# Wide tiles for the later columns and waves of combinations at the start, in an eight-core Strassen-Winograd kernel

### What does this kernel compute?

```python
# x: (8, 2048, 2048) f32; Wa, Wx: (2048, 2048); 8 experts of rank 64
xn = layernorm(x)
r = sigmoid(xn @ Wa.T + ba)
i = sigmoid(xn @ Wx.T + bx)
a = exp(-8 * softplus(-Lam) * r)
u = sqrt(1 - a**2) * (i * xn)
h[t] = a[t] * h[t-1] + u[t]                     # along the sequence
probs = softmax(xn @ Wr.T + br)
e, w = argmax(probs), max(probs)                # per token
ffn = w * ((xn @ A[e].T) @ B[e].T) / 64
out = x + h + ffn
```

### What does the change do?

Two parts.

First, the start. T1 and T2 of the first chunk are no longer made on TensorE (four matmuls by plus or minus the identity into PSUM, and from there split) but by one DVE subtraction each in SBUF; T3 and X3 stay on TensorE, with 64 of the 128 matmuls at L730. The centring of every third tile goes from DVE to POOL, which reads a copy of the mean in SBUF; the low parts of T1 and T2 are made by POOL. The list is ordered in waves: products P1 and P2 come in between, then T1, then T2, then T3 and X3 together; for the experts' units of the first chunk P5 (which reads T1) stands ahead of P6 (which reads T2).

Second, the later columns. A step `s` reads its four tiles with two DMAs instead of four, centres them in one DVE operation of 128x1024 and scales them in another, instead of eight operations of 128x256; T1 and T3 come from one operation of 128x512. The splits go in four pieces of up to two tiles instead of seven of one, through two staging buffers of two tiles instead of three of one. There are more steps of the list between an operation and the wait for it. The scale now stays in PSUM bank 2 through the building, and the products P2, P5 and P3 of the units 0 to 15 share bank 3, where P2 had bank 2 for itself. The loads for the later columns' statistics are one per about 0.86 items of the list and start one item after unit 0, in place of two per item.

```diff
@@ -59,15 +59,15 @@
 SOURCE = {"P1": "A11", "P2": "A12", "P6": "S2", "P5": "S1", "P7": "S3",
           "P3": "S4", "P4": "A22"}
 XD, WB, YB0 = 16, 6, 7
-MADE = {"T1": (5, (("B12", 1), (0, -1))), "T3": (2, ((6, 1), ("B12", -1))),
-        "T2": (1, ((2, 1), (0, 1))), "X3": (3, ((4, 1), (1, -1)))}
+EORD = (("P5", "P6", "P7", "P3", "P4"), ("P6", "P5", "P7", "P3", "P4"))
+MADE = {"T3": (2, 1, 0), "X3": (3, 4, 1)}
 
 
 def items():
 
     out = [(0, u, n) for n in ("P1", "P2") for u in EU]
     for c in range(2):
-        out += [(c, u, n) for n in ("P6", "P5", "P7", "P3", "P4") for u in EU]
+        out += [(c, u, n) for n in EORD[c] for u in EU]
         out += [(c, 0, "P1"), (c, 0, "P2")]
         for u in range(UNITS):
...
 
 ROLE = roles()
 GATED = [(0, 0), (0, 1), (1, 0), (1, 1), (0, 2), (0, 3), (1, 2), (1, 3)]
-SPLITS = ((0, 0), (6, 3), (5, 0), (1, 3), (2, 1), (4, 2), (3, 3))
+SPLITS = ((0, (0, 4)), (3, (6,)), (0, (5, 3)), (2, (2, 1)))
 
 
 def extras():
...
+    q = AT[0, 1, "P1"]
     for n in range(32):
-        put(after, q + n // 2, "later load", n)
-        put(after, q + n // 2 + 1, "later sum", n)
-    for hh, q in ((0, AT[0, 2, "P4"]), (1, AT[0, 8, "P7"])):
+        put(before, q + n * 6 // 7, "later load", n)
+        put(after, q + n * 6 // 7 + 1, "later sum", n)
+    put(after, q + 28, "roots")
+    for hh, q in ((0, q + 29), (1, q + 79)):
         put(after, q, "diagonals", hh)
-        put(before, q + 1, "spread", hh)
-        put(after, q + 2, "land", 8 * hh, (0, 1, 2, 3))
-    for s in range(16):
-        q = (AT[0, 2, "P4"] if s < 8 else AT[0, 8, "P7"]) + 3 + 6 * (s % 8)
-        for k in range(6):
-            put(after, q + k, "build", s, k)
-        if s % 8 < 7:
-            put(after, q + 4, "land", s + 1, (0,))
-            put(after, q + 6, "land", s + 1, (1, 2))
-            put(after, q + 7, "land", s + 1, (3,))
-        for k, m in ((1, 0), (2, 1), (3, 2), (4, 3), (5, 4), (5, 5), (6, 6)):
-            put(after, q + k + 1, "keep", s, m)
-        put(after, q + 6, "build", s, 6)
+        put(before, q + 1, "spread", hh, 0)
+        put(before, q + 2, "spread", hh, 1)
+        put(before, q + 3, "land", 8 * hh)
+        for kt in range(8):
+            r, s = q + 5 + 6 * kt, 8 * hh + kt
+            for k in range(4):
+                put(after, r + k, "build", s, k)
+            put(before, r + 2, "keep", s, 0)
+            put(before, r + 2, "keep", s, 1)
+            put(before, r + 4, "keep", s, 2)
+            put(before, r + 4, "keep", s, 3)
+            if kt < 7:
+                put(before, r + 4, "land", s + 1)
     last = UNITS - 1
     for name, parts in (("P1", ((0, 0),)), ("P2", ((4, 0),)), ("P6", ((1, 0), (1, 1))),
                         ("P5", ((5, 0),)), ("H1", ((0, 1), (5, 1))), ("P7", ((2, 0), (2, 1))),
...
         for name in ("A21", "A22"):
             add(("load", 0, u, name))
-    add(("mean", 0))
+    for n in range(XD):
+        add(("mean", 0, n))
+    add(("mean out", 0))
     for n in range(XD):
         add(("centre", 0, n))
+        add(("mean", 1, n))
+    add(("mean out", 1))
     add(("scale", 0))
-    add(("mean", 1))
+    add(("prep", 0))
     for kt in range(8):
         add(("norm", 0, kt))
+        add(("split", 0, kt))
     for n in range(XD):
         add(("centre", 1, n))
-    add(("prep", 0))
-    for kt in range(8, 16):
-        add(("norm", 0, kt))
+    add(("product", 0))
     add(("prep", 1))
+    add(("product", 1))
+    for kt in range(8):
+        add(("norm", 0, kt + 8))
+        add(("split", 4, kt))
     add(("scale", 1))
-    add(("norm", 1, 0))
-    add(("norm", 1, 8))
-    item(0, False, False)
     add(("prep", 2))
-    item(1, False, False)
-    for kt in range(9):
-        if kt < 7:
-            add(("norm", 1, kt + 1))
-            add(("norm", 1, kt + 9))
-        for name, k in (("T1", kt), ("T2", kt - 1), ("T3", kt), ("X3", kt - 1)):
-            if 0 <= k < 8:
-                add(("made", name, k))
-        if kt == 2:
+    add(("product", 2))
+    for kt in range(8):
+        add(("norm", 1, kt))
+        add(("T1", kt))
+        add(("split", 5, kt))
+        if kt == 3:
+            add(("combine", 4))
             add(("prep", 3))
-        if kt == 4:
-            add(("combine", 4))
-        if kt == 6:
+            add(("post", 0))
+        if kt == 5:
             add(("combine", 5))
             add(("prep", 4))
-    item(2, False)
-    for q in range(3, NP):
+            add(("post", 1))
+    add(("product", 3))
+    add(("post", 2))
+    add(("product", 4))
+    for kt in range(8):
+        add(("norm", 1, kt + 8))
+        add(("T2", kt))
+        add(("split", 1, kt))
+        if kt == 2:
+            add(("prep", 5))
+            add(("post", 3))
+        if kt == 4:
+            add(("combine", 6))
+            add(("prep", 6))
+    add(("product", 5))
+    add(("post", 4))
+    add(("combine", 7))
+    for kt in range(8):
+        add(("made", "T3", kt))
+        add(("made", "X3", kt))
+        add(("split", 6, kt))
+        if kt == 1:
+            add(("prep", 7))
+        if kt == 4:
+            add(("prep", 8))
+    add(("post", 5))
+    for q in range(6, NP):
         item(q)
     return steps
 
@@ -275,8 +300,8 @@
...
     wb = [w[:] for w in wf] + [aux[:], btb[:].bitcast(F32)]
     auxh = [half(aux, o) for o in range(2)]
     T = [half(pa, i) for i in range(5)]
-    BMT, BRT = T[0], T[1]
-    DIAG = [[pa[:, 1024 + 512 * w + 128 * i:1152 + 512 * w + 128 * i] for i in range(4)]
+    BMT = T[0]
+    DIAG = [[pa[:, 512 + 512 * w + 128 * i:640 + 512 * w + 128 * i] for i in range(4)]
             for w in range(2)]
-    LT = [pa[:, 1024 + 256 * i:1280 + 256 * i] for i in range(4)]
-    PAIR = [pa[:, 2048 + 256 * i:2304 + 256 * i].bitcast(F16) for i in range(3)]
+    LT = [pa[:, 512 + 256 * i:768 + 256 * i] for i in range(4)]
+    PAIR = [pa[:, 1536 + 512 * i:2048 + 512 * i].bitcast(F16).rearrange(
+        "p (s w n) -> p s w n", s=2, w=2) for i in range(2)]
     sign16 = T[4].bitcast(BF16)
     SIGN = {1: sign16[:, 256:384], -1: sign16[:, 384:512]}
     MB, VB, TMPB = (4, 6), (5, 7), (4, 6, 5)
...
             q.wait_ge(hg_in[i % NR][i])
-            if kb == 0 and c == 0 and hp in (1, 4):
-                q.wait_ge(dve_x["spread", hp // 4], act_x["spread", hp // 4])
             for o in range(2):
                 bh = btb[:, o * 1024 + kb * 128:o * 1024 + kb * 128 + 128]
                 bl = btb[:, o * 1024 + 512 + kb * 128:o * 1024 + 512 + kb * 128 + 128]
@@ -665,12 +713,10 @@
                     return None
                 if name == "P1":
                     return act_r["sig", 0, 16 + u, 2]
-                return dve_r["add", 0, 15, "P2" if u == -2 else "P3"]
+                return dve_x["n", 15] if u == -2 else dve_r["add", 0, 15, "P3"]
             if name == "P1":
                 return act_r["sig", c, u - 2, 2] if u > 1 else act_r["copy", c, u - 2, "P4"]
-            if name == "P2":
-                return dve_r["add", c, u - 1, "P2"] if u else dve_r["add", c, -2, "P3"]
-            return dve_r["add", c, u - 1, "P3"]
+            return dve_r["add", c, u - 1, "P3"] if name == "P2" else dve_r["add", c, u, "P2"]
 
         def product(i):
             c, u, name = ITEMS[i]
...
             odd = u % 2
-            other = (B_, B_, C_) if u >= 0 else (B_ + odd, ) * 3
+            other = C_ if u >= 0 else 2 + odd
             b, start, stop = {"P1": (odd, True, False), "P6": (odd, False, False),
                               "P7": (odd, False, False), "P4": (odd, False, True),
-                              "P2": (other[0], True, True), "P5": (other[2], True, False),
-                              "P3": (other[2], False, True)}[name]
+                              "P2": (other, True, True), "P5": (other, True, False),
+                              "P3": (other, False, True)}[name]
             j = XCOMBO[name]
             q.wait_ge(*weight_of(i))
             free = bank_before(c, u, name)
@@ -701,13 +747,12 @@
...
                 mm.then_inc(pe_made.up(name, kt), 1)
                 earlier_made[made % 3] = split_of(0, j, kt)
                 made += 1
             elif k == "spread":
-                hh = a[0]
+                hh, w = a
                 q.wait_ge(dve_x["diagonals", hh], cst_in["ones"])
-                for w in range(2):
-                    q.wait_ge(dve_r["y", 0, 3 * hh, w])
-                    for i in range(4):
-                        mm = tensor.matmul(bank[YB[w]][:, ks(i)], ones[:], DIAG[w][i],
-                                           start=True, stop=True, skip_group_check=True)
-                mm.then_inc(pe_spread.up(hh), 1)
+                if w:
+                    q.wait_ge(act_x["spread", hh])
+                else:
+                    q.wait_ge(dve_x["n", 7] if hh else dve_r["add", 0, -2, "P3"])
+                for i in range(4):
+                    mm = tensor.matmul(bank[SCB][:, ks(i)], ones[:], DIAG[w][i],
```

(154 more changed lines are left out.)

157 lines of the change are left out of this document (71 added, 86 removed).

### Where does the old version spend its time?

One profiled execution on the slowest core, in us unless ns is written; L12 is line 12 of the kernel. 1 busy time (PEld: TensorE's weight loads), 2 busy tenths in 40 slices (PEclk: granted clock), 3 DMA queues, 4 the chain that ended last, 5 costly groups with the idle time before them and its releaser, 6 DMA issues.

```text
span 1788.2 us, 23620 instructions; the slowest of 8 cores (1772.0 to 1788.2 us)
## 1 busy us (share of the span) xinstructions
PE 1633.8 (91%) x7424; PEld 737.2 (41%) x7424; DVE 1014.4 (57%) x1148; ACT 710.6 (40%) x1016; POOL 783.0 (44%) x448
## 2 busy tenths in 40 slices
PE   8868998879877979999899799999999999999997
PEld 3323453334333334444344345544444444444443
DVE  3562333858557484858676454355646464655645
ACT  3552234253433435343444222444353434353442
POOL 0633351435555363646555343543434353534441
PEclk9988998999998998999999899999999999999999
DMA  9001036543535443453536960332333323233332
GB/s 271 17 1 55 17 113 170 146 154 107 145 112 140 125 134 90 138 158 112 147 125 178 300 216 9 110 130 99 131 110 109 119 93 119 83 118 95 107 107 71
DMA packets 110107, 213.61 MB, mean 119 GB/s; under 512 B 11040, under 2 KB 52384, under 8 KB 108192
## 3 DMA queue, kind: packets, MB, share of 16 engines
q1 hardware_dynamic: 104624, 207.72, 38.6%
q10 hardware_dynamic: 5360, 4.37, 0.7%
HBM read 176.40 MB, written 35.65 MB: 119 GB/s over the span
## 4 chain that ended last, share of the span: by engine, by line
PE 56%; DVE 15%; issue 9%; DMA 9%; ACT 5%; POOL 3%; SPq 2%; DVEq 1%; ACTq 0%; POOLq 0%
PE pb L694 46%; PE pb L641 5%; DMA xd<-pa 4%; POOL ring L1328 2%; DMA pa<-xT 2%; DVE pa L1149 2%; DMA pa<-x 2%; PE pb L708 2%; DVE ch L1039 1%; DVE wf L1126 1%; ACT ring L977 1%; DVE pa L1160 1%; DVE ch L1050 1%; DVE ch L1064 1%; PE pb L730 1%
## 5 line engine op out<-in xcount | busy, mean ns | idle before, releaser
L694 PE MATMUL pb<-xs,ring 128*128 128x512 f16 x6048 | 1341.2, 383 | 66.5 <-DVE ch L1007 26.0
L694 PEld LDWEIGHTS pb<-xs,ring 128*128 128x128 bf16 x6048 | 595.0, 99 | 797.6 <-issue 106.8
L1328 POOL TENSOR_TENSOR ring<-wf,ring 128x1024 bf16<-128x1024 f32 x244 | 564.3, 2315 | 741.5 <-ACT ring L977 716.7
L977 ACT ACTIVATE ring<-wf 128x1024 bf16<-128x1024 f32 x244 | 254.7, 1047 | 210.3 <-DVE wf L1136 73.6
L1007 DVE TENSOR_TENSOR ch<-ch,pb 128x512 f32<-128x512 f32 x96 | 65.6, 683 | 309.4 <-PE pb L694 230.9
L641 PE MATMUL pb<-ring,btb 128*128 128x512 bf16 x768 | 183.9, 391 | 26.3 <-DMA ring<-hgd 26.2
L802 ACT ACTIVATE ch<-pb 128x512 f32<-128x512 f32 x104 | 61.3, 589 | 213.6 <-PE pb L694 213.6
L1328 POOL TENSOR_TENSOR pa<-pa 128x256 f16<-128x256 f32 x112 | 108.6, 975 | 80.8 <-ACT pa L870 80.8
L641 PEld LDWEIGHTS pb<-ring,btb 128*128 128x128 bf16 x768 | 76.3, 100 | 124.2 <-issue 39.5
L870 ACT ACTIVATE pa<-pa 128x256 f16<-128x256 f32 x112 | 44.9, 409 | 171.7 <-DMA xd<-pa 94.1
L1039 DVE SCALAR_TENSOR_TENSOR ch<-ch 128x512 f32<-128x512 f32 x64 | 55.1, 861 | 73.7 <-ACT ch L777 73.7
(11 more groups left out here) (108 smaller groups left out, 1001.3 us busy)
## 6 DMA issues: line engine op xcount, KB each, us to landing
wf<-wu SPq DMA_DIRECT2D x142, 512.0 KB, 4.8
ring<-hgd SPq DMA_DIRECT2D x64, 512.0 KB, 5.3
out<-ch SPq DMA_DIRECT2D x64, 256.0 KB, 2.8
ch<-xT SPq DMA_DIRECT2D x62, 256.0 KB, 6.7
xd<-pa SPq DMA_DIRECT2D x112, 128.0 KB, 4.0
xs<-xd SPq DMA_DIRECT2D x14, 1024.0 KB, 16.4
aux<-btu SPq DMA_DIRECT2D x32, 256.0 KB, 5.5
pa<-x SPq DMA_DIRECT2D x32, 256.0 KB, 7.4
```

The source lines that it names most:

```text
L694: mm = tensor.matmul(bank[b][:], w[:, ks(kt)], xc(j, kt, lo_x), start=(start and kt == 0 and n == 0), stop=(stop and kt == 7 and n == 2), ...
L977: scalar.activation(hilo(i)[0], wb[ROLE[c, u][SOURCE[name]]], AF.Copy).then_inc(act_w.up("hi", i), 1)
L1328: pool.tensor_tensor(dst, src, hi, ALU.subtract).then_inc(mark.up(*key_of), 1)
```

### How fast was the old version?

| | |
|---|---|
| three runs, us | 1789.69, 2013.88, 2023.47 (median 2013.88) |
| profiled execution, its own time | 1789.69 us |
| its span, slowest core (core 3) | 1788.2 us |
| spans of the 8 cores | 1772.0 to 1788.2 us, granted clock 0.963 to 0.969 |
| busy, core 3 | PE 1633.8, DVE 1014.4, POOL 783.0, ACT 710.6 us |

### What was predicted before the run?

TensorE was taken to bound the kernel, 1633.8 of 1788.2 us busy. The sum was 1789 - 25 (start) - 40 (idle time) - 10 (clock) + 5 (shared bank) = about 1719 us; predicted 1720 us, 8 times in 10 between 1675 and 1785.

### What happened to the run time?

New time over old: 0.9628, so faster.

The changed kernel took 1722.61 us in the median of four runs (1719.82, 1721.48, 1723.73, 1879.62). The ratio to the kernel before is 0.9628, 95% interval [0.9596, 0.9661]: 3.7% faster, some 66 us. The ratio leaves out executions in which the cores of a die ran at a lower clock, which is why it doesn't follow from the medians (1901.79 us before, of 2013.88, 1789.69, 2023.47 and 1786.6).

What follows compares the result with a forecast made beforehand.

Steps and rivals of the forecast that it cites:

- the base of the sum: Whole kernel: terms subtracted from 1789 us, with forecast and range referring to an execution like the profiled one (1789.69 us).
- The start: Start of the kernel: fewer sign matmuls, less waiting and products between the waves win 25 us.
- The first chunk: From 300 to 1100 us: about 40 us of idle time and 10 us of clock won, 5 us given back.
- The shared bank: Bank 3: P5 now has to await P2's addition, which gives back 5 us.
- Its two reasons: Start: half the sign matmuls go, about 19 us of PE work, and about half of the 20.1 us wait.
- a little: Start: POOL's added centring and splits take back a little of the gain, with no size of its own.
- 40 of idle time: From 300 to 1100 us: half of PE's 95 us idle time comes back, about 40 us.
- 10 of clock: From 300 to 1100 us: less idle time, which costs again in speed, wins 10 us of clock.
- no wait would come right behind its transfer: Later columns' building, wide tiles: no wait comes right behind its transfer; DVE had waited 44.1 us, ACT 94.1 us.
- The width: Later columns' building: eight DVE operations of about 0.77 us become two, estimated at 1.7 to 2.2 us each.
- The rival that was named: Both chunks: PE waits 1 to 2 us per unit for DVE additions, about 1825 us; chance of slower 0.10.

### Where the prediction was right, and which of its steps failed

The forecast was 1720 us, in the range 1675 to 1785, from 1789.69 us of the profiled execution: a ratio of 0.961. Measured were 1722.61 us and 0.9628. Time and direction came out as forecast.

**The step that failed is the base of the sum.** The sum subtracts its terms from 1789 us, the fastest of three times that were listed with a median of 2013.88 us, and a single sentence ties the forecast to that execution. Read against the median, 1720 us is a change of 14.6%; measured was one of 3.7%, some 66 us, and only on the base of 1789.69 us do the 70 us of the terms meet it. A forecast of a change should be stated as a ratio to the execution that was profiled.

**Three terms were mis-sized too, and their errors cancelled.** The start was priced at 25 us and gave 16.4. The first chunk was priced at 45 us, with the building as the only cause, and gave 53.6, of which only 30.9 lie in the building's stretches; the 22.4 us in the stretch of the statistics' loads had no term of their own. The shared bank was priced at 5 us, and what was left of the wait is 1.6. That 16.4 and 53.6 make the same 70 us as 25 and 45 is luck.

**The main cause.** The kernel is 3.7% faster, first because the building of the second chunk's combinations no longer holds up DVE and ACT, whose read-outs and weight splits TensorE needs: 30.9 us of the 70.3 between the traces. In the first chunk PE's wait for read-outs by DVE fell from 26.0 to 1.6 us, for those by ACT from 14.9 to nothing, for POOL's weight splits from 19.2 to nothing. Behind it is ACT's whole wait in front of the building's splits, from 171.7 to 44.7 us (of it for stores, from 94.1 to 12.5): ACT works through its list in order, and a read-out that stands behind such a wait comes late to DVE and so to PE. Two properties are each needed for that: with centring and scaling in narrow operations again the changed kernel was 23 us slower, with the slack between its steps taken out 28 us, with both 50 us (ratio 0.991 in place of 0.9628), and ACT's wait was then 161.7 us. These prices are those of the new form and exceed its gain, so they do not say how the 30.9 us divide. The wider staging buffers, the two DMAs and the fewer splits were never taken back alone; their part is open. Second, the stretch of the statistics' loads gave 22.4 us: with the old spacing of the loads it took 12.4 us longer again, of which 5 to 8 reached the end. Third, the start: alone it gave 23 us (ratio 0.9872), 17.8 of them before the first routing matmul.

**The start, forecast 25 us, measured 16.4 in the trace.** Its two reasons, half of the sign matmuls and half of the wait for their low parts, held. Half of the sign matmuls saved 23.9 us of PE (38.7 to 14.8), more than the 19 that were counted, and their wait fell by 15.4. The term that was mis-sized is what the new order costs, which had only "a little" for POOL's part: before the first routing matmul PE idled 36.8 us in the kernel before and 35.3 in the changed one, so nearly the whole gain is in its work (146.4 to 131.5 us). The second half's mean matmuls stand one by one between the first half's squares, so the squares ended later, the first reciprocal on DVE started at 59.0 us in place of 41.2, and PE then waited 12.6 us for the next square. With the means (and the centring that hangs on them) put behind the squares again the routing matmul came 12.6 us earlier and the kernel took 8 us less (0.9581); the start's gain would then have been 29 us. So 25 us was a fair price for what was described, and the interleaving, which the diff shows, was not priced.

**The first chunk, forecast 45 us (40 of idle time, 10 of clock, less 5 for the shared bank), measured 53.6.** Between the first routing matmuls of the two chunks PE idled 104.3 us before and 60.4 after, 43.9 less, though the wait for `hgd` (the experts' gated activations, read back from DRAM) rose by 22.8; and its work took 784.3 us before and 774.6 after, 9.7 less, which answers to the 10 of clock: from 500 to 700 us the granted clock (1 is the level of 2.4 GHz, 0.5 that of 1.2) was 0.91 and 0.90 before and 0.98 and 0.93 after, while PE idled 37.1 us of those 200 before and 16.1 after. The bank is a term that was too large: P5 waiting for P2's addition was priced at 5 us, and all waits for DVE's read-outs together are 1.6 us. An addition of 0.69 us had the product P6, 24 matmuls of 0.379 us, to be done in. No run gave P2 its own bank back.

**That no wait would come right behind its transfer** held by half. ACT's wait for stores fell from 94.1 to 12.5 us. DVE's wait for landing tiles only fell from 44.1 to 37.7, and PE waited 1.6 us for DVE's read-outs all the same: the forecast took both waits as the cost, but what counts is how late a wait makes the read-out behind it. With the slack taken out, DVE waited 28.2 us for its tiles, less than with it, and the kernel was 28 us slower.

**The width.** The forecast had two wide operations of 1.7 to 2.2 us, an estimate from other operations, for eight of 0.77. The wide ones took 1.85 and 1.22 us. The narrow ones of the kernel before had taken 0.76 (centring) and 0.62 (scaling), so 0.77 was too much. The scaling, which reads its second operand from PSUM, took 1.220 to 1.222 us in all 16 cases. The centring, with both operands in SBUF, had a median of 1.226 us but went up to 3.143, and took 1.851 in the mean (duration in ns, least, median and most):

```profile
L1200 DVE TENSOR_TENSOR pa<-pa x16: 1218/1226/3143, 415.1 to 890.5; 128x1024 f32<-128x1024 f32 x16
...
L1203 DVE TENSOR_TENSOR pa<-pa,pb x16: 1220/1221/1222, 418.0 to 891.8; 128x1024 f32<-128x1024 f32 x16
```

The Trainium skill, SBUF — State Buffer, section "SBUF: two separate sides", says that VectorE and GpSimd share one pair of ports under an exclusive lock, which a VectorE operation with two SBUF inputs takes against a GpSimd operation that reads SBUF; whichever starts first has it for its whole length. The trace agrees: the seven stretched centrings are those that began during a low-part operation of POOL, and each ended 1.08 us behind that operation's end. The two that began 0.1 us ahead of one took 1.218 us. Scalings that began or ran beside such an operation of POOL, seven of the 16, were not stretched. Moving the scale to PSUM was thus part of what shortened DVE's work, though no run says what it is worth in time: in operations of 128x256 scaling took 619 ns in the mean from SBUF, in the kernel before, and 421 from PSUM, in the run with narrow operations.

Of the narrow operations' 25 us more of DVE (74.2 and 49.1 us), 15 are fixed cost: eight at the median of 0.42 us are 3.36 us, two at 1.22 are 2.45, times 16. The Trainium skill, VectorE: DVE Perf Modes, section "The TRN2 errata — SBUF-src ops pay a fixed extra latency per instruction", gives (N + 151)/0.96 ns for an f32 operation of N columns, which is 424 ns for 256 and 1224 ns for 1024. The traces agree within 2%, at medians of 418 (the narrow run) and 1226.

**The rival that was named**, one bank for P2, P5 and P3 and 1825 us, didn't come in the changed kernel: the second chunk, which has no building and the same sharing, took 716.4 us before and 716.1 after.

**Another rival that the prediction didn't see:** the old building cost time in its first half only. It might have been the place in the units' order. Moved by 3 items it lost in other stretches (94.4 in place of 108.5 us, but 104.3 in place of 88.9) and took the same time, 1.0009; the changed form pays in neither place.

**What took its place.** The wait for hgd went from 26.2 to 49.0 us. With the stores put behind the loads in the queue it fell to 35.9 and the time didn't move (0.9631), since the waits for diagonals and read-outs rose as much. What bounds the first chunk now isn't settled by these runs.

### What carries over to other kernels?

Where engines walk through one list in order, ask of each wait not how long it is but what stands behind it in that engine's order: a wait of 7.42 us for a store cost TensorE 8.54 us because a PSUM read-out stood behind it, while in the changed kernel DVE waited 37.7 us for tiles and TensorE only 1.6 for DVE's read-outs. Space between dependent steps and fewer, wider operations were both needed here, and the prices of giving them up added (23 and 28 us, together 50). Divide a gain by stretches before naming its cause: of the 53.6 us in the first chunk 22.4 lay outside the building. When work for a later stage is put between the pieces of an earlier one, price the delay of what the earlier one feeds: one half's mean matmuls between the other half's squares cost 12.6 us at the start.

### What did the runs show of the hardware that wasn't expected?

Two VectorE operations of the same size (128x1024, f32), a subtraction and a multiplication, differed in where the second operand lay: with it in PSUM 16 of 16 took 1.220 to 1.222 us, seven of them beside a GpSimd operation; with it in SBUF they took 1.218 to 3.143 us. The stretch is not a slowing but a wait: all seven stretched ones ended 1.08 us behind the end of the GpSimd operation in whose course they had begun, at least 1.1 us after their own start.

A change that removed 13.1 us of one wait of TensorE (the order in SyncE's queue) moved the time by 0.0003 of it, and a shift of the old building by 3 items exchanged some 15 us between stretches with no effect on the sum. A single wait, and a single stretch, are poor measures of a change in such a kernel.
